# Segment sums with stacked 64-position blocks, one pair of the z projection moved into the first chunk, row statistics ahead of the front

## Chip, cores and metric

The kernel runs on one core of a Trainium2 chip. The metric is device time in microseconds, the median of several executions. A core has TensorE (PE: matmuls and transposes through its 128x128 array, with results in PSUM), VectorE (DVE), ScalarE (ACT: activation functions and scaled copies), GpSimd (POOL), SyncE (SP: issues DMAs here) and 16 DMA engines. Each engine runs its own instructions in order; semaphores tie them together.

## The reference, cut to what matters

A layer of a Mamba-2 mixer with a gated mixture of experts beside it, on x of 8 batches x 512 positions x 512:

```python
xn = layernorm(x)
zxbcdt = xn @ W_in                        # z 1024, xbc 1280, dt 16 columns
xbc = silu(causal_conv1d(xbc, conv_w, conv_b))      # 4 taps
dt = softplus(dt + dt_bias)
y = ssd(xbc_x, dt, A, B, C, D)            # 16 heads of 64, state 128
y = gated_rmsnorm(y, z, norm_w)           # y * silu(z), normalized
s = y @ W_out
g = silu(moe(xn))                         # 8 experts, top 2, and a shared one
out = x + s * g
```

Inside `ssd` every head h needs, for positions s <= l of one chunk, `exp(dA[s+1] + ... + dA[l])` with `dA = dt * A`: the exponential of a segment sum. The kernel works in chunks of 128 positions, so it needs a 128x128 table of segment sums for each head and chunk.

## The kernel before, in words

Three stages follow each other: the mixer (a loop over 8 batches, to about 750 us), the shared expert with the routing, and the experts with the output projection. The change touches the mixer alone.

Numbers are kept to nearly float32 precision by splitting an operand into a rounded part ("hi", type float32r) and the rest ("lo"): `project` runs three matmuls (hi x hi, hi x lo, lo x hi) for each of 4 slices of 128 rows of the contraction. One tile of 128 output columns x 512 positions is 12 matmuls. Two tiles are a pair, `p0` to `p8` (PAIRS = 9): `p0` to `p4` are the convolved columns (XP = 5), `p5` to `p8` are z. A pair fills one slot of 1024 columns of PSUM.

One batch on PE, in order (L511 to L588): `dtg` (dt and the router's logits), `p0`, the turned dt, `p1` to `p5`, `sums` (cumulated dA), `p6`, `front(0)`, `p7`, `p8`, then for each chunk c of 4: `off{c}` (C times state, not for c = 0), `new{c}` (B times decayed x, not for c = 3), `y{c}` (x against the decay table, and the turned `yoff`), `front(c+1)` and `turn_next(c)` (the next batch's normalized rows, transposed). For c = 3, `turn_next` goes ahead of `y3`.

`front(c)` on PE (L477) computes C^T B and turns B and x (`cb{c}`, `xt{c}`), then for two halves of 8 heads (`seg{c}0`, `seg{c}1`) the segment sums: the table `after_r` (1 where row > column) against `seg_rhs`, which holds for each head a 128x128 table of dA masked by `upto` (1 where row <= column). POOL makes `seg_rhs_hi` for a half in one operation (`masked`, L373), ACT makes `seg_rhs_lo` head by head (`masked`, L633). A half is 4 matmuls of 512 columns.

Around it: ACT exponentiates the sums in PSUM (L650) after copying `btok` (L647), which waits for DVE's `cbm`; DVE's `front` makes `cbm` (L833), `xdt` (L839), `decay` (L845, two halves, from the exponentials) and, for c > 0, `yoff` (`state_part`, L822). DVE then runs, per chunk: `state` (L870 or L872, from `new{c}`), `gate_y(c-1)` (y times silu(z), L829), `turned(c-1)` (lo part of the next batch's rows, L777), `ybuf` (L885, from `y{c}`), `front(c+1)`. POOL runs `xD` (`skip`, L382, behind `ybuf`), `xdec` (L394), the scaling of `state` (L398) and `masked(c+1)`, in this order by chunk. For `p5` to `p8` ACT writes silu into `zs` (L679). Exp and silu belong to different function tables of ACT; the change from one to the other shows as ACT_TABLE_LOAD.

DVE's `layernorm` of the batch after (L714: statistics, a Newton iteration for the inverse root, normalizing, which lets `turn_next` start) stands behind `front(0)`. Then come the choice of the two experts (L854 to L863) and chunk 0.

What sets the order of waits is the PSUM ring: slot names (`uses["D"]`) are dealt in order to three slots of 1024 columns, and a use may start when the use three places before it on this list has been taken (`wait_room`). Two small slots (`uses["S"]`) serve the rest. The front of chunk 0 stands ahead of `p7` (FRONT_AT = 7).

SP stores `ybuf` by chunk, loads the next x rows early in the batch, and in the last batch loads the shared expert's weights as soon as `p8` is full (L437, `load_shared`), over the input weights' place.

Of the kernel before, what the change touches and what calls it, by code (L numbers as in the profile page):

```python
# [30 lines left out]
P = 128  # L31
# [14 lines left out]
def program(nc, x, W_in, conv_w, conv_b, A, D, dt_bias, norm_w, W_out, gate_w, w_gate, w_up, w_down,  # L46
# [63 lines left out]
    with outer:  # L110
# [57 lines left out]
        with stage:  # L168
            sb = Region(free_at, SBUF_TO)

            def sem(name):
# [7 lines left out]
            after_r = sb("after_r", [P, P], F32R)  # L179
# [17 lines left out]
            dt_, dA, dA_lo, dt_in, u, w1, ln_w, tmp = [  # L197
                sb(n, [P, C, NHEADS]) for n in ("dt", "dA", "dA_lo", "dt_in", "u", "w1", "ln_w", "dt_tmp")]
            dA_hi = sb("dA_hi", [P, C, NHEADS], F32R)
            nothing = sb("nothing", [P, 8])  # L200
# [4 lines left out]
            seg_rhs = [sb(f"seg_rhs_{p}", [P, 2, HH, P], F32R) for p in ("hi", "lo")]  # L205
# [63 lines left out]
            seg_hi = sem("seg_hi")  # L269
            seg_lo = sem("seg_lo")  # L270
# [77 lines left out]
            def _(pool):  # L348
# [61 lines left out]
            def _(sp):  # L410
# [15 lines left out]
                def batch(b, last=False):  # L426
# [22 lines left out]
            def _(pe):  # L449
# [26 lines left out]
                with pe.Fori(0, B) as b:  # L476
                    def front(c):  # L477
# [13 lines left out]
                        for half in range(2):  # L491
                            name = f"seg{c}{half}"
                            wait_room(pe, b, name)
                            pe.wait_ge(seg_hi, b * 2 * C + 2 * c + half + 1)
                            pe.wait_ge(seg_lo, b * 2 * C + 2 * c + half + 1)
# [1482 lines left out]
```

## Time and profile before

| | us |
|---|---|
| median of 3 runs | 1809.24 (1809.2 to 1809.97) |
| the profiled execution | 1807.0 |
| its span, first to last instruction | 1805.1 |
| PE busy | 1742.0 (97%) |
| DVE busy | 1024.5 (57%) |
| ACT busy | 787.6 (44%) |
| POOL busy | 590.5 (33%) |
| TensorE clock granted, mean | 0.994 of full |

Times of rows are from the profiled execution. A timeline row groups neighbouring instructions of one form: start, length until the last one ends, engine, line, operation, what it writes and reads, shapes, count, and in brackets the idle time before it with what ended the idle time. Matmuls overlap in their records: one of 512 columns is shown as 0.39 us long, and the next one starts before it ends. A float32 matmul shows as more than one record.

### The profile page before, as it was taken

What the parts mean: (1) busy time and instruction counts of PE and PEld (TensorE: products, weight loads), DVE (VectorE), ACT (ScalarE), POOL (GpSimd) and SP (SyncE); (2) the same over time, 40 slices, a digit from 0 to 9 for tenths busy, and PEclk for the clock granted to TensorE, in tenths of its full rate; (3) what the DMA queues carried; (4) which work ended last, traced back from release to release, by engine and by line L of the source; (5) the groups of instructions that cost most, each with busy time, mean ns of one, the idle gap of its engine ahead of it and who ended that gap; (6) DMA issues with size and microseconds to landing.
All of it is one profiled execution on the core that took longest, in us unless ns stands there. A gap on an engine that the chain in (4) does not pass through costs nothing. (4 is left out here: it accounts for less than half of the span.)

```text
span 1805.1 us, 28655 instructions
## 1 busy us (share of the span) xinstructions
PE 1742.0 (97%) x9296; PEld 1453.8 (81%) x9297; DVE 1024.5 (57%) x1824; ACT 787.6 (44%) x1571; POOL 590.5 (33%) x686
## 2 busy tenths in 40 slices
PE   4999999999999999889999999899999999999999
PEld 3878787878787877678888888799999999987887
DVE  5777777777777687885333343333333333226776
ACT  3746565656565656612222232333333343332332
POOL 1252525242434343800000020333433334328651
PEclk9999999999999999999999999999999999999999
DMA  7321212030303032523433221723332332228996
GB/s 229 135 89 51 96 43 107 32 117 23 128 11 135 4 139 70 193 106 120 162 117 113 107 84 47 257 76 129 120 106 91 129 129 71 81 87 288 359 340 211
DMA packets 95764, 222.63 MB, mean 123 GB/s; under 512 B 18608, under 2 KB 30896, under 8 KB 91504
## 3 DMA queue, kind: packets, MB, share of 16 engines
q1 hardware_dynamic: 76144, 186.15, 28.2%
q0 software_dynamic: 10960, 35.92, 6.4%
q10 hardware_dynamic: 8624, 0.10, 0.3%
q8 instruction: 20, 0.33, 0.1%
q14 instruction: 16, 0.13, 0.0%
HBM read 139.04 MB, written 83.10 MB: 123 GB/s over the span
## 5 line engine op out<-in xcount | busy, mean ns | idle before, releaser
L457 PE MATMUL psD<-xnT_hi,w_in_hi 128*128 128x512 f32 x576 | 227.1, 394 | 1.6 <-DVE ybuf L885 1.6
L457 PE MATMUL psD<-xnT_hi,w_in_lo 128*128 128x512 f32 x576 | 225.2, 391 | 0.0
L457 PE MATMUL psD<-xnT_lo,w_in_hi 128*128 128x512 f32 x576 | 224.7, 390 | 0.0
L373 POOL TENSOR_TENSOR seg_rhs_hi<-upto,dA_hi 128x1024 fp32r<-128x1024 f32 x64 | 135.9, 2146 | 235.7 <-DVE dA_lo L812 235.7
L768 DVE SCALAR_TENSOR_TENSOR acc<-psD,cw,acc 128x511 f32<-128x511 f32 (+2 forms) x240 | 168.5, 743 | 28.3 <-ACT acc L625 24.7
L633 ACT ACTIVATE seg_rhs_lo<-upto,dA_lo 128x128 fp32r<-128x128 f32 x512 | 153.9, 396 | 0.0
L1605 PE MATMUL psG<-we_hi,xsT_hi 128*128 128x352 f32 x552 | 146.2, 346 | 5.4 <-issue 4.4
L1751 DVE TENSOR_TENSOR hid<-psG,gate 128x352 f32<-128x352 f32 x69 | 36.1, 524 | 201.2 <-ACT gate L1684 201.1
L1286 DVE TENSOR_TENSOR s_hid<-s_psG,s_gate 128x512 f32<-128x512 f32 (+1 forms) x48 | 33.2, 691 | 196.2 <-ACT s_gate L1226 195.9
L1605 PE MATMUL psG<-we_lo,xsT_hi 128*128 128x352 f32 x552 | 134.2, 324 | 0.0
L1605 PE MATMUL psG<-we_hi,xsT_lo 128*128 128x352 f32 x552 | 134.1, 324 | 0.0
L457 PEld LDWEIGHTS psD<-xnT_hi,w_in_hi 128*128 128x128 f32 x576 | 108.7, 189 | 26.4 <-DVE ybuf L885 4.5
L457 PEld LDWEIGHTS psD<-xnT_hi,w_in_lo 128*128 128x128 f32 x576 | 108.4, 188 | 23.0
L457 PEld LDWEIGHTS psD<-xnT_lo,w_in_hi 128*128 128x128 f32 x576 | 108.6, 189 | 21.9
L1684 ACT ACTIVATE gate<-psG 128x352 f32<-128x352 f32 x69 | 32.1, 465 | 215.4 <-PE psG L1605 215.4
L382 POOL TENSOR_TENSOR acc<-xbc,d_col 128x1024 f32<-128x1024 f32 x32 | 60.8, 1899 | 192.0 <-ACT xbc L662 100.8
L625 ACT ACTIVATE acc<-psD,cb,cw 128x512 f32<-128x512 f32 x80 | 57.9, 775 | 122.9 <-PE psD L457 122.1
L1565 POOL TENSOR_TENSOR tick<-tick 128x1 f32<-128x1 f32 x70 | 24.1, 344 | 255.0 <-PE psT L1590 252.0
L1879 PE MATMUL psY<-wo_hi,yT_hi 128*128 128x512 f32 x256 | 100.5, 392 | 4.8 <-DVE yT_lo L1919 2.7
L1879 PE MATMUL psY<-wo_hi,yT_lo 128*128 128x512 f32 x256 | 100.3, 392 | 0.0
L1879 PE MATMUL psY<-wo_lo,yT_hi 128*128 128x512 f32 x256 | 100.2, 391 | 0.0
L1605 PEld LDWEIGHTS psG<-we_lo,xsT_hi 128*128 128x128 f32 x552 | 96.9, 189 | 0.0
(247 smaller groups left out, 4233.3 us busy)
## 6 DMA issues: line engine op xcount, KB each, us to landing
expert_rows<-eo SPq DMA_DIRECT2D x69, 256.0 KB, 2.0
mixer_y<-ybuf SPq DMA_DIRECT2D x32, 512.0 KB, 2.6
s_y_in<-mixer_y SPq DMA_DIRECT2D x32, 512.0 KB, 3.3
y_raw<-mixer_y SPq DMA_DIRECT2D x32, 512.0 KB, 6.4
xrow<-_attn_hidden_states_dram SPq DMA_DIRECT2D x9, 1024.0 KB, 6.5
xn_rows<-xrow SPq DMA_DIRECT2D x8, 1024.0 KB, 4.7
xn_turned<-xnT_hi SPq DMA_DIRECT2D x8, 1024.0 KB, 8.4
xn_turned<-xnT_lo SPq DMA_DIRECT2D x8, 1024.0 KB, 10.3
```

Source lines behind the costliest of these rows:

```text
L373: g.tensor_tensor(seg_rhs[0][:, half], upto[:, :].unsqueeze(1).to_broadcast([P, HH, P]), by_head(dA_hi[:, c, hs].bitcast(F32), P), ALU.mul ...
L382: g.tensor_tensor(xD[:, :, :], xbc[:, 0:XT, c * P:(c + 1) * P], d_col[:, :].unsqueeze(2).to_broadcast([P, XT, P]), ALU.mult).then_inc(xD_d ...
L457: ins = t.matmul(dst, w[s][:, k, j * P:(j + 1) * P], xnT[m][:, k, :], start=(n == 0), stop=(n == 3 * KH - 1))
L625: ins = s.activation(acc[:, j % 2, i, :], ps(f"p{j}")[:, i * L:(i + 1) * L], ACT.Identity, bias=cb[:, ct:ct + 1], scale=cw[:, ct, TAPS - 1 ...
L633: ins = s.activation(seg_rhs[1][:, half, i, :], upto[:, :], ACT.Copy, scale=dA_lo[:, c, h:h + 1])
L768: ins = v.scalar_tensor_tensor(out=a, in0=ps(f"p{j}")[:, i * L:(i + 1) * L - sh], scalar=cw[:, ct, tap:tap + 1], in1=a, op0=ALU.mult, op1= ...
L1286: v.tensor_tensor(hid[part, j % 2, :], psG[part, j % 2, int(j < SF), :], gate[part, j % 2, :], ALU.mult).then_inc(hid_done, 1)
L1565: g.tensor_tensor(tick[:, 1:2], tick[:, 1:2], tick[:, 1:2], ALU.add).then_inc(tick_made, 1)
L1605: ins = t.matmul(psG[:, g, 0:I], xsT[a][:, k, :], we[slot][c][:, c0:c0 + I], start=(m == 0), stop=(m == 3 * KH - 1))
L1684: s.activation(gate[:, :], psG[:, 0, 0:I], ACT.Silu).then_inc(gate_done, 1)
L1751: v.tensor_tensor(hid[:, :], psG[:, 1, 0:I], gate[:, :], ALU.mult).then_inc(hid_done, 1)
L1879: ins = te.matmul(psY[:, t % 2, :], yT[t % 2][a][:, k * P:(k + 1) * P], wo[c][:, k, :], start=(m == 0), stop=(m == 3 * XT - 1))
```

## The change

1. Segment sums. A pair of stacked blocks of 64 positions: `dA_2[i]` holds on its partitions 0 to 63 the hi part, and on 64 to 127 the lo part, of block i (positions 64 i to 64 i + 63). Tables `upto_2`, `after_2[0]`, `after_2[1]` are stacked in the same way. `seg_rhs[0]` is 128 columns a head (block 0 counts for all later positions), made by POOL; `seg_rhs[1]` is 64 columns a head (block 1 counts for the positions of block 1 alone), made by ACT. PE runs for each group of 4 heads one matmul of 512 columns and one of 256, whose output is columns 64 to 127 of each head's 128.
2. Pair `p8` (LAST) leaves the dense pairs and runs in chunk 0, behind `front(1)` and `turn_next(0)`; ACT's silu of it stands behind its `front(1)`; DVE's `gate_y(0)` waits for it; the ring's order follows.
3. DVE's `layernorm` is cut in two: `statistics` ahead of `front(0)`, `normalize` behind it.
4. At the start, POOL makes six more tables by selects, and DVE combines them in three operations where one copy stood.

```diff
-            for j in range(PAIRS):
+            LAST = PAIRS - 1
+            for j in range(LAST):
                 if j == FRONT_AT:
                     front(0)
                 uses["D"].append(f"p{j}")
...
                     front(c + 1)
+                if c == 0:
+                    uses["D"].append(f"p{LAST}")
                 uses["S"].append(f"xn{c}")
...
+                g.affine_select(out=upto_low, in_=ones[:, :], compare_op=ALU.is_ge, fill=0.0,
+                                base=BLOCK, pattern=[[1, P]], channel_multiplier=-1).then_inc(halves_made, 1)
...
-                            g.tensor_tensor(seg_rhs[0][:, half], upto[:, :].unsqueeze(1).to_broadcast([P, HH, P]),
-                                            by_head(dA_hi[:, c, hs].bitcast(F32), P), ALU.mult).then_inc(seg_hi, 1)
+                            g.tensor_tensor(seg_rhs[0][:, half], upto_2[:, :].unsqueeze(1).to_broadcast([P, HH, P]),
+                                            by_head(dA_2[0][:, c, hs], P), ALU.mult).then_inc(seg_0, 1)
...
                     if last:
-                        wait_full(sp, b, f"p{PAIRS - 1}")
+                        wait_full(sp, b, f"p{LAST}")
                         load_shared(sp)
...
-                                for part in range(2):
-                                    ins = t.matmul(ps(name)[:, q * 512:(q + 1) * 512], after_r[:, :],
-                                                   seg_rhs[part][:, half, hs, :].rearrange("p h l -> p (h l)"),
-                                                   start=(part == 0), stop=(part == 1))
+                                to = ps(name)[:, q * 512:(q + 1) * 512]
+                                t.matmul(to, after_2[0][:, :], seg_rhs[0][:, half, hs, :].rearrange("p h l -> p (h l)"),
+                                         start=True, stop=False, skip_group_check=True)
+                                ins = t.matmul(to.rearrange("p (h l) -> p h l", l=P)[:, :, BLOCK:], after_2[1][:, :],
+                                               seg_rhs[1][:, half, hs, :], start=False, stop=True,
+                                               skip_group_check=True)
...
-                    for j in range(PAIRS):
+                    for j in range(LAST):
                         if j == FRONT_AT:
                             front(0)
+                        pair(j)
...
                             front(c + 1)
-                        if c + 1 < C:
                             turn_next(c)
+                        if c == 0:
+                            pair(LAST)
...
-                            ins = s.activation(seg_rhs[1][:, half, i, :], upto[:, :], ACT.Copy,
-                                               scale=dA_lo[:, c, h:h + 1])
-                        ins.then_inc(seg_lo, 1)
+                            ins = s.activation(seg_rhs[1][:, half, i, :], upto_2[:, 0:BLOCK], ACT.Copy,
+                                               scale=dA_2[1][:, c, h:h + 1])
+                        ins.then_inc(seg_1, 1)
...
                     for c in range(C):
                         if c + 1 < C:
                             front(c + 1)
+                        if c == 0:
+
+                            silu_z(LAST)
                         wait_full(act, b, f"xn{c}")
...
-                v.tensor_copy(after_r[:, :], after[:, :]).then_inc(w_lo, 1)
+                dve.wait_ge(halves_made, 6)
+                part = [xdt[:, i * P:(i + 1) * P] for i in range(5)]
+                v.tensor_tensor(upto_2[:, :], upto[:, :], part[0], ALU.max)
+                v.tensor_tensor(after_2[0][:, :], part[1], part[2], ALU.add)
+                v.tensor_tensor(after_2[1][:, :], part[3], part[4], ALU.mult).then_inc(w_lo, 1)
...
-                    v.tensor_tensor(dA_lo[:, :, :], dA[:, :, :], dA_hi[:, :, :].bitcast(F32), ALU.subtract
-                                    ).then_inc(dA_done, 1)
+                    for i in range(2):
+
+                        rows = slice(i * BLOCK, (i + 1) * BLOCK)
+                        v.tensor_copy(dA_2[i][0:BLOCK], dA_hi[rows].bitcast(F32))
+                        ins = v.tensor_tensor(dA_2[i][BLOCK:P], dA[rows], dA_hi[rows].bitcast(F32), ALU.subtract)
+                    ins.then_inc(dA_done, 1)
...
                         wait_taken(dve, b, f"y{c}")
+                        if c == 0:
+                            wait_taken(dve, b, f"p{LAST}")
...
+                    statistics(b + 2)
                     front(0)
-                    layernorm(b + 2)
+                    normalize()
```

## Rows read from the trace of the kernel before

**Rows 1.** Busy time by stretch, second batch: stretch, then each engine with counts, clock, DMA.

```profile
212.40:251.80 39.40, 39.40 (x179) 32.72 (x180) 25.19 (x46) 21.12 (x37) 5.66 (x3) 1.00 0.35 129
251.80:265.70 13.90, 13.90 (x68) 11.69 (x67) 10.80 (x32) 11.64 (x24) 5.62 (x3) 1.00 0.00 0
265.70:301.60 35.90, 34.93 (x258) 24.41 (x256) 30.71 (x51) 20.39 (x48) 22.57 (x11) 1.00 0.08 33
```

**Rows 2.** Timeline of PE, second batch.

```profile
212.39 0.50 PE L457 MATMUL psD<-xnT_hi,w_in_hi 128*128 128x512 f32 x1 [0.22 <-DVE ybuf L885]
...
254.82 0.39 PE L457 MATMUL psD<-xnT_hi,w_in_hi 128*128 128x512 f32 x1
...
265.70 1.88 PE L562 MATMUL psD<-xdec,btok 128*128 128x512 f32 x4
...
273.01 1.88 PE L553 MATMUL psD<-state,xbc 128*128 128x512 f32 x4
275.23 1.98 PE L562 MATMUL psD<-xdec,btok 128*128 128x512 f32 x4 [0.34 <-DVE decay L845]
...
285.84 1.98 PE L562 MATMUL psD<-xdec,btok 128*128 128x512 f32 x4 [0.41 <-POOL xdec L394]
...
301.61 0.50 PE L457 MATMUL psD<-xnT_hi,w_in_hi 128*128 128x512 f32 x1 [0.23 <-DVE ybuf L885]
```

**Rows 3.** Timeline of DVE, second batch, from the first front on.

```profile
252.30 0.29 DVE L833 TENSOR_TENSOR cbm<-psS,upto 128x128 f32<-128x128 f32 x1 [6.08 <-PE psS L485]
...
258.13 2.46 DVE L718 BATCH_NORM_STATS2 stats<-xrow 128x6 f32<-128x512 f32 x4
...
263.81 1.92 DVE L735 TENSOR_SCALAR xrow<-xrow,mv,rstd 128x512 f32<-128x512 f32 x4
...
267.02 0.17 DVE L863 COPY top<-best_b 128x4 f32 x1
267.62 1.23 DVE L872 COPY state<-psD 128x1024 f32<-128x1024 f32 x1 [0.43 <-PE psD L562]
...
273.95 2.35 DVE L845 TENSOR_TENSOR decay<-psD,cbm 128x1024 f32<-128x1024 f32 x2 [1.70 <-ACT psD L650]
...
277.35 1.21 DVE L870 TENSOR_TENSOR state<-psD,state 128x1024 f32<-128x1024 f32 x1
...
280.64 1.23 DVE L885 TENSOR_TENSOR ybuf<-psD,acc 128x1024 f32<-128x1024 f32 x1
...
283.49 2.35 DVE L845 TENSOR_TENSOR decay<-psD,cbm 128x1024 f32<-128x1024 f32 x2 [0.30 <-ACT psD L650]
...
287.86 1.22 DVE L870 TENSOR_TENSOR state<-psD,state 128x1024 f32<-128x1024 f32 x1 [0.88 <-PE psD L562]
```

**Rows 4.** Timeline of ACT, second batch, the front of chunk 1.

```profile
271.52 1.28 ACT L650 ACT_TABLE_LOAD   x1
272.82 1.93 ACT L650 ACTIVATE psD<-psD 128x1024 f32<-128x1024 f32 x2
```

**Rows 5.** Timeline of POOL, second batch, chunks 1 and 2.

```profile
274.97 1.90 POOL L398 TENSOR_TENSOR state<-state,ex 128x1024 f32<-128x1024 f32 x1 [0.21 <-PE psD L553]
...
283.80 1.91 POOL L394 TENSOR_TENSOR xdec<-xdt,ex 128x1024 f32<-128x1024 f32 x1
```

**Rows 6.** One line, L1605 (experts), 352 columns: ns min/median/max, first and last start.

```profile
L1605 PE MATMUL psG<-we_lo,xsT_hi x552: 317/323/495, 1145.9 to 1613.3; 128*128 128x352 f32 x184
```

**Rows 7.** Timeline of DVE at the start.

```profile
24.63 0.22 DVE L748 CAST after_r<-after 128x128 fp32r<-128x128 f32 x1
```

**Rows 8.** Timelines of SP and ACT, and median time to landing of x rows.

```profile
219.65 0.40 SPq L432 DMA_DIRECT2D xrow<-_attn_hidden_states_dram  x1
...
xrow<-_attn_hidden_states_dram SPq DMA_DIRECT2D x9, 1024.0 KB, 6.5
...
712.12 0.40 SPq L337 DMA_DIRECT2D ws_raw<-L_ffn_sw_gate_dram  x1
...
743.38 2.18 ACT L695 ACTIVATE ws_hi<-ws_raw 128x512 fp32r<-128x512 f32 x4
```

More of the change, by code:

```diff
@@ L178, in program @@
             dtg_raw = sb("dtg_raw", [P, KH, P])
-            after_r = sb("after_r", [P, P], F32R)
+            BLOCK = P // 2
+            upto_2 = sb("upto_2", [P, P])
+            after_2 = [sb(f"after_2{i}", [P, P], F32R) for i in range(2)]
             cw = sb("cw", [P, CT, TAPS])
@@ L196, in program @@
             dtgT = sb("dtgT", [P, L])
-            dt_, dA, dA_lo, dt_in, u, w1, ln_w, tmp = [
-                sb(n, [P, C, NHEADS]) for n in ("dt", "dA", "dA_lo", "dt_in", "u", "w1", "ln_w", "dt_tmp")]
+            dt_, dA, dt_in, u, w1, ln_w, tmp = [
+                sb(n, [P, C, NHEADS]) for n in ("dt", "dA", "dt_in", "u", "w1", "ln_w", "dt_tmp")]
             dA_hi = sb("dA_hi", [P, C, NHEADS], F32R)
+            dA_2 = [sb(f"dA_2{i}", [P, C, NHEADS]) for i in range(2)]
             nothing = sb("nothing", [P, 8])
@@ L204, in program @@
             ex = sb("ex", [P, 3, C, NHEADS])
-            seg_rhs = [sb(f"seg_rhs_{p}", [P, 2, HH, P], F32R) for p in ("hi", "lo")]
+            seg_rhs = [sb(f"seg_rhs_{i}", [P, 2, HH, n], F32R) for i, n in enumerate((P, BLOCK))]
             decay = sb("decay", [P, 2, HH, P])
@@ L268, in program @@
             dA_done = sem("dA_done")
-            seg_hi = sem("seg_hi")
-            seg_lo = sem("seg_lo")
+            halves_made = sem("halves_made")
+            seg_0 = sem("seg_0")
+            seg_1 = sem("seg_1")
             cbm_done = sem("cbm_done")
@@ L360, in _ @@
                                 base=0, pattern=[[-1, P]], channel_multiplier=1).then_inc(const_made, 1)
-                pool.wait_ge(const_made, 6)
+                upto_low, first_after, second_after, whole_after, over = (xdt[:, i * P:(i + 1) * P] for i in range(5))
+                g.affine_select(out=upto_low, in_=ones[:, :], compare_op=ALU.is_ge, fill=0.0,
+                                base=BLOCK, pattern=[[1, P]], channel_multiplier=-1).then_inc(halves_made, 1)
+                g.affine_select(out=second_after, in_=ones[:, :], compare_op=ALU.is_gt, fill=0.0,
+                                base=-BLOCK, pattern=[[-1, P]], channel_multiplier=1).then_inc(halves_made, 1)
+                g.affine_select(out=over, in_=ones[:, :], compare_op=ALU.is_gt, fill=0.0,
+                                base=BLOCK, pattern=[[-1, P]], channel_multiplier=1).then_inc(halves_made, 1)
+                pool.wait_ge(const_made, 6)
+                pool.wait_ge(halves_made, 3)
+                g.affine_select(out=upto_low, in_=upto_low, compare_op=ALU.is_ge, fill=0.0,
+                                base=-BLOCK, pattern=[[0, P]], channel_multiplier=1).then_inc(halves_made, 1)
+                g.affine_select(out=first_after, in_=after[:, :], compare_op=ALU.is_ge, fill=0.0,
+                                base=BLOCK - 1, pattern=[[0, P]], channel_multiplier=-1).then_inc(halves_made, 1)
+                g.affine_select(out=whole_after, in_=after[:, :], compare_op=ALU.is_ge, fill=1.0,
+                                base=-BLOCK, pattern=[[0, P]], channel_multiplier=1).then_inc(halves_made, 1)
                 pool.wait_ge(param_loaded, 16 * NPARAM)
@@ L519, in _, with pair @@
                     ins.then_inc(is_full("dtg"), 1)
-                    for j in range(PAIRS):
-                        if j == FRONT_AT:
-                            front(0)
+                    def pair(j):
                         first = ZT + 2 * j if j < XP else 2 * (j - XP)
@@ L529, in _ @@
                         ins.then_inc(is_full(f"p{j}"), 1)
+                    for j in range(LAST):
+                        if j == FRONT_AT:
+                            front(0)
+                        pair(j)
                         if j == 0:
@@ L668, in _, with silu_z @@
                             masked(0, j - (XP - 3))
-                    for j in range(XP, PAIRS):
+                    def silu_z(j):
+                        wait_full(act, b, f"p{j}")
+                        i = 2 * (j - XP)
+                        s.activation(zs[:, i:i + 2, :].rearrange("p t l -> p (t l)"), ps(f"p{j}"), ACT.Silu
+                                     ).then_inc(is_taken(f"p{j}"), 1)
+                    for j in range(XP, LAST):
                         if j == FRONT_AT:
@@ L676, in _ @@
                             act.wait_ge(rows_zeroed, 16 * SPARE)
-                        wait_full(act, b, f"p{j}")
-                        i = 2 * (j - XP)
-                        s.activation(zs[:, i:i + 2, :].rearrange("p t l -> p (t l)"), ps(f"p{j}"), ACT.Silu
-                                     ).then_inc(is_taken(f"p{j}"), 1)
+                        silu_z(j)
                     for c in range(C):
@@ L712, in then_read, with statistics @@
                     dve.wait_ge(own, n_own[1] + n_own[0])
-                def layernorm(n):
+                def statistics(n):
                     dve.wait_ge(x_loaded, n * 16)
@@ L737, in layernorm @@
                     ins.then_inc(ln_done, 1)
-                layernorm(1)
+                statistics(1)
+                normalize()
                 for k in range(KH):
```

6 lines of the change are left out of this document (4 added, 2 removed).

## The prediction

> **What bounds the kernel now.** The page's busy shares come first; they put TensorE (PE) far ahead of VectorE (DVE) and ScalarE (ACT). Such a share says that PE is loaded, not that it ends last everywhere. So I cut one batch (the second) into three stretches [rows 1]: the dense pairs up to `front(0)`, `front(0)` with the last two pairs, and the four chunks. PE is busy 39.40 of 39.40 us, 13.90 of 13.90 and, in the chunks, 34.93 of 35.90; DVE 25.19, 10.80 and 30.71. The dense stretch is PE's alone; in the chunks PE and DVE are both nearly full, and the order of the waits decides. One batch lasts 301.61-212.39 = 89.22 us [rows 2].
>
> Then the timelines. The next batch's `p0` waits for DVE's `ybuf` (L885) [rows 2], so the batch ends with DVE. From decay(1) at 273.95 on, DVE's waits are 0.30 us for ACT's exp(2) and 0.88 us for PE's `new2` [rows 3]. And `new2` had waited for POOL's `xdec(2)` [rows 2, 5], which follows `ybuf(1)` (280.64) by way of `skip(2)`. The chunks are a DVE chain with short trips through ACT, PE and POOL. A shorter matmul is worth its time only if it brings that chain forward.
>
> **The segment sums.** A 512-column matmul lasts 0.39 us and the next starts 0.227 us on: the 48 of two pairs take 265.70-254.82 = 10.88 us [rows 2]. A 352-column one lasts 0.323 [rows 6]: 0.066 less for 160 columns, 0.00041 us a column, so 256 columns come at 0.227-0.106 = 0.12 us. Of the eight matmuls of a `front` four shrink: 0.43 us, 1.7 a batch, 14 in eight. Bounds for one: 0.11 us (half) below, 0.23 (a full one) above, since its output leaves out every other 64 columns of PSUM, which no row of before does. I take 0.12: in the rows the length is what matters.
>
> The Trainium skill (PSUM — Partial Sum Buffer, the property table ahead of its first section) says that any non-contiguous access pattern slows matmuls significantly. No row here agrees or disagrees, as no matmul of before writes with gaps. This speaks against the edit; rival C is that mechanism.
>
> **The moved pair** takes 5.44 us [rows 2] in either place. On the old batch's clock:
> `p7` starts 0.43 earlier and only one pair follows, so `new0` is at 265.70-5.44-0.43 = 259.83. DVE is done with decay(0) at 258.13 [rows 3], the statistics having gone from behind it. They last 263.81-258.13 = 5.68 us and go into the gap of 6.08 ahead of `cbm(0)` [rows 3], 0.4 to spare (their x rows land by 219.65+6.5 = 226.2 [rows 8]). Normalize and the choice of experts take 267.19-263.81 = 3.38 [rows 3] and end at 261.5; DVE's copy of `state` is due 267.62-265.70 = 1.92 after `new0`, at 261.75. It just fits. Were the statistics left behind decay(0), DVE would be 5.4 us late.
> From `new0` to `off1` it was 273.01-265.70 = 7.31, now 6.88: `p8` starts at 266.71 and `off1` at 272.15, 0.86 sooner than before. Decay(1) came 273.95-265.70 = 8.25 after `new0`: now 268.08, and its end 2.27 later has 3.7 us of slack under `p8`, in which DVE idles.
> POOL scales the state 274.97-273.01 = 1.96 after `off1` starts and takes 1.90 [rows 2, 5]: to 276.0. DVE's `state(1)` goes at 276.05, before 277.35: a lead of 1.30. `gate_y(0)` now waits for the silu of `p8`: full at 272.2, in `zs` by 273.3, wanted at 277.2. `ybuf(1)` follows at 279.34, with the same lead. `new1` no longer waits for decay(1) (0.34 us [rows 2]), so `y1` is in time.
>
> **Two more table loads.** A change between silu and exp costs ACT 272.82-271.52 = 1.30 us [rows 4]. So far it stood ahead of exp(1). Now silu of `p8` runs between exp(1) and exp(2): one load back to silu, hidden under `p8`'s matmuls, and one between `btok(2)` and exp(2), in DVE's chain, since `btok` waits for `cbm`. Decay(2) starts at 283.49-1.30+1.30 = 283.49, as before: the lead is spent on the load. But before, DVE then waited 0.88 us for `new2`, and this wait goes. POOL keeps the lead: its `xdec(2)` ended at 285.71 [rows 5], now 284.4. `new2` waits for the first half of decay(2), 284.7, and is full at 286.8. Decay(2) and `yoff(2)` take 277.35-273.95 = 3.40 and end at 286.9. `state(2)` goes at 286.95 instead of 287.86: 0.9 us gained, and the rest of DVE's chain is the old one: exp(3) needs no load, `seg31` still waits for `ybuf(2)`, and PE, 0.3 us further ahead of DVE at the end, waits longer for `ybuf(3)`. So 0.9 of PE's 1.7 us comes through.
>
> The skill (ScalarE: Activation LUTs, "What ACT_TABLE_LOAD costs") puts a drain of 1.38 us beside each load of 1.283. The trace agrees with the load and not with the drain: exp starts 1.30 after the load does [rows 4]. It is rival D.
>
> **Small edits.** ACT's `masked` writes 64 columns for 128, at most as long as now; ACT waits there anyway. POOL's keeps its size. DVE's `dA_lo` becomes four operations on 64 partitions, +0.4 us ahead of conv(2), absorbed where conv(4) waits for ACT; if not, the statistics would be 0.4 late and use up their margin. At the start one copy of 0.24 us becomes three operations of that size [rows 7] ahead of `w_lo`, for which PE waits: +0.4 once (0 to 0.6). POOL's six selects end long before. In the last batch the loads of the shared weights wait for `p8`, 6.5 us later: issued at 718.7 for 712.12, landed 12 us on, wanted by ACT at 743.38 [rows 8]. Hidden; uncovered it would cost 6.5.
>
> **Sum.** 8 x (-0.9) + 0.4 = -6.8 us. The profiled execution took 1807.0 (span 1805.1 and 1.9 around it), so 1800.2; the median of the runs is 2.2 above it, 1809.24: 1802.4 us.
>
> **Rivals.**
> A, PE decides the chunks: the extra load is hidden and a batch gains the 1.7 of the sums and PE's waits of 0.34, 0.41 and 0.23 [rows 2], 2.7 us; 22 in all, 1788. Against it: DVE's 30.71 us of work and the load's place behind `btok`. Its half version, the load alone hidden, leaves the state's scaling of chunk 2 as the next limit: 1.4 a batch, 1798.
> B, no change: a gapped matmul costs as much as a full one (0.23). `off1` is at 273.0, the lead 0.45, decay(2) 0.85 late, `state(2)` at 287.85, and with the start's 0.4: 1809.6. For it: no row shows such an output. Any other link that is 0.9 us longer than I read it does the same.
> C, slower, by the gapped output: with x for one such matmul, the eight of fronts 0 and 1 cost the chain 8 x (x-0.12), so a batch loses 8 x (x-0.23). It decides (over 0.2%) from x = 0.29. At 0.46, twice a full one, that is 1.8 a batch: 1824. Against it: every length in the rows goes at the same rate.
> D, slower, by a tail of the load: exp(2) 1.36 later than I have it makes `state(2)` 0.45 later than before, 4 us in all with the start: 1813. Against it: the 1.30 above.
>
> **Chances.** Forecast 0.60 (gains 4 to 11, own range 1798 to 1805), A 0.10 with its half version, B 0.18, C 0.10, D 0.02. A measurement here can tell 0.2%, 3.6 us, from no change. Same is B and 0.04 of the forecast's low end, 0.22; slower C and D, 0.12; faster 0.66. The range holds the forecast, A's half version and B, 1797 to 1809.8; C, D and the full A, some 0.18, lie outside.
>
> **What would show it.** In the profile after: gapped matmuls 0.12 us apart; DVE idle 3.7 us ahead of `yoff(1)`; a load right ahead of exp(2), and DVE waiting 1.6 us for it; `new2` released by DVE's decay, no longer by POOL; `p0` waiting 0.7 for `ybuf`; a batch of 88.3 us. I am wrong if a batch is under 87.5 or over 89, if the statistics push `cbm(0)` back, or if the load sits elsewhere.

## The result, and the profile after

| | before | after |
|---|---|---|
| median, us | 1809.34 (1809.2 to 1809.97, 4 runs) | 1820.21 (1819.74 to 1822.49, 4 runs) |
| ratio | | 1.0063, interval 1.0051 to 1.0075 |
| profiled execution, us | 1807.0 | 1820.15 |
| its span, us | 1805.1 | 1818.4 |
| TensorE clock granted, mean | 0.994 | 0.992 |
| one batch, mean, third `ybuf` to third `ybuf`, us | 89.24 | 90.49 |

The change costs 10.9 us; 1802.4 was forecast, and the time is outside the range of 1797.0 to 1809.8. The loss is in the mixer. PE starts the next stage at 760.81 for 750.48, 10.33 us later, and 8 batches of 1.25 with 0.44 at the start make 10.4. In the profiled pair the later stages differ by 3 us more; the medians do not show that.

The stretches of the second batch, as in [rows 1] (stretch, then busy time of each engine with counts, clock, DMA):

```profile
215.37:254.80 39.43, 39.43 (x179) 32.75 (x180) 30.92 (x70) 20.26 (x37) 5.65 (x3) 1.00 0.34 129
254.80:268.70 13.90, 13.90 (x95) 11.00 (x93) 11.52 (x30) 10.78 (x24) 5.88 (x4) 1.00 0.00 0
268.70:305.90 37.20, 33.66 (x233) 24.47 (x231) 28.72 (x32) 21.46 (x50) 21.50 (x11) 1.00 0.08 32
```

The dense stretch is as long as before, with the statistics now in it (DVE busy 30.92 for 25.19). The middle one is cut at other instructions. In the last one PE is busy 33.66 of 37.20 us. Its timeline says whom it waits for, to be set beside [rows 2]:

```profile
263.04 1.88 PE L590 MATMUL psD<-xdec,btok 128*128 128x512 f32 x4
...
268.40 0.40 PE L522 MATMUL psD<-seg_rhs,after 128*128 128x512 f32 x1
268.63 0.28 PE L524 MATMUL psD<-seg_rhs,after 128*128 128x256 f32 x1
268.78 0.47 PE L522 MATMUL psD<-seg_rhs,after 128*128 128x512 f32 x1
...
288.56 1.98 PE L590 MATMUL psD<-xdec,btok 128*128 128x512 f32 x4 [0.88 <-DVE decay L893]
297.10 0.47 PE L522 MATMUL psD<-seg_rhs,after 128*128 128x512 f32 x1 [1.73 <-DVE ybuf L934]
305.85 0.50 PE L480 MATMUL psD<-xnT_hi,w_in_hi 128*128 128x512 f32 x1 [0.35 <-DVE ybuf L934]
```

The 256-column matmul with gaps in its output is followed after 0.12 to 0.15 us (forecast 0.12), and `new2` waits for DVE's decay and no longer for POOL. PE's long wait, 1.73 us, is for a `ybuf` of DVE. DVE, beside [rows 3]:

```profile
277.40 1.23 DVE L868 TENSOR_TENSOR yoff<-psD,ex 128x1024 f32<-128x1024 f32 x1 [3.55 <-PE psD L581]
279.47 1.22 DVE L919 TENSOR_TENSOR state<-psD,state 128x1024 f32<-128x1024 f32 x1 [0.84 <-POOL state L421]
280.62 1.67 DVE L877 TENSOR_TENSOR ybuf<-ybuf,zs 128x1024 f32<-128x1024 f32 x1
...
287.28 2.36 DVE L893 TENSOR_TENSOR decay<-psD,cbm 128x1024 f32<-128x1024 f32 x2 [1.70 <-ACT psD L679]
...
290.69 1.22 DVE L919 TENSOR_TENSOR state<-psD,state 128x1024 f32<-128x1024 f32 x1
291.82 2.92 DVE L877 TENSOR_TENSOR ybuf<-ybuf,zs 128x1024 f32<-128x1024 f32 x1
294.67 0.68 DVE L819 TENSOR_TENSOR xnT_lo<-psS,xnT_hi 128x512 fp32r<-128x512 f32 x1
295.41 0.06 DVE L822 MEMSET nothing<- 128x1 f32 x1
295.64 1.23 DVE L934 TENSOR_TENSOR ybuf<-psD,acc 128x1024 f32<-128x1024 f32 x1 [0.17 <-issue]
```

Lines L877 here and L829 in the kernel before are `gate_y`, y times silu(z). The same `gate_y` of 128x1024 is shown as 1.67 and as 2.92 us, with no wait in brackets. Before the change these two were 1.33 and 1.51:

```profile
278.48 1.33 DVE L829 TENSOR_TENSOR ybuf<-ybuf,zs 128x1024 f32<-128x1024 f32 x1
...
289.00 1.51 DVE L829 TENSOR_TENSOR ybuf<-ybuf,zs 128x1024 f32<-128x1024 f32 x1
```

and the two of the last chunk, 1.22, in both kernels. An instruction that is stretched is not an idle engine: no view of waits shows the loss. POOL beside them, first before, then after:

```profile
276.83 4.74 POOL L373 TENSOR_TENSOR seg_rhs_hi<-upto,dA_hi 128x1024 fp32r<-128x1024 f32 x2
...
287.52 4.74 POOL L373 TENSOR_TENSOR seg_rhs_hi<-upto,dA_hi 128x1024 fp32r<-128x1024 f32 x2
```

```profile
279.31 4.74 POOL L396 TENSOR_TENSOR seg_rhs<-upto,dA 128x1024 fp32r<-128x1024 f32 x2
...
289.91 3.75 POOL L396 TENSOR_TENSOR seg_rhs<-upto,dA 128x1024 fp32r<-128x1024 f32 x2
```

Two masked halves take 3.75 us or 4.74 here. Where POOL takes 4.74, `gate_y` is short; where POOL takes 3.75, `gate_y` takes 2.92. In each of these four meetings one of the two engines pays.

### The profile page after: what moved, and what is told of

Its sections match the earlier page's. It is cut to its first block and busy times, and to the rows that moved or that the text cites. A ratio compares the mean times of both kernels' runs of the same rounds, so it can differ in the third digit from the quotient of the medians.

```text
span 1818.4 us, 28737 instructions
## 1 busy us (share of the span) xinstructions
PE 1733.8 (95%) x9296; PEld 1450.0 (80%) x9297; DVE 1062.0 (58%) x1850; ACT 781.9 (43%) x1587; POOL 579.6 (32%) x692
## 5 line engine op out<-in xcount | busy, mean ns | idle before, releaser
L396 POOL TENSOR_TENSOR seg_rhs<-upto,dA 128x1024 fp32r<-128x1024 f32 x64 | 129.5, 2044 | 239.6 <-DVE dA L858 239.6
L662 ACT ACTIVATE seg_rhs<-upto,dA 128x64 fp32r<-128x64 f32 x512 | 126.3, 342 | 0.0
L893 DVE TENSOR_TENSOR decay<-psD,cbm 128x1024 f32<-128x1024 f32 x64 | 75.4, 1219 | 40.6 <-ACT psD L679 40.6
```

The source lines that it names most:

```text
L396: g.tensor_tensor(seg_rhs[0][:, half], upto_2[:, :].unsqueeze(1).to_broadcast([P, HH, P]), by_head(dA_2[0][:, c, hs], P), ALU.mult).then_i ...
L662: ins = s.activation(seg_rhs[1][:, half, i, :], upto_2[:, 0:BLOCK], ACT.Copy, scale=dA_2[1][:, c, h:h + 1])
L893: v.tensor_tensor(decay[:, half], ps(f"seg{c}{half}").rearrange("p (h l) -> p h l", l=P), cbm[:, :].unsqueeze(1).to_broadcast([P, HH, P]), ...
```

## The theory, and its rivals

**Theory L.** `gate_y` (DVE, both inputs in SBUF) and a POOL operation on SBUF of 128x1024 do not run at once. The one that starts first goes through, the other waits inside its own record. From the rows: the second of two POOL operations of 1.90 us starts 1.85 us after the first (3.75-1.90), and a waiting `gate_y` gets its turn 1.77 us after POOL's start, a figure fitted to one row (before: asked at 278.48, 1.33 long for an undisturbed 1.22, POOL's start at 276.83). With it, the other lengths beside a whole POOL operation follow:

| `gate_y` | asked at | POOL's operation under way since | 1.22 + wait | measured |
|---|---|---|---|---|
| before, chunk 2 | 289.00 | 287.52 | 1.51 | 1.51 |
| after, chunk 1 | 280.62 | 279.31 | 1.68 | 1.67 |
| after, chunk 2 | 291.82 | 289.91+1.85 = 291.76 | 2.93 | 2.92 |
| part 1 alone, chunk 1 | 281.67 | 279.77+1.85 = 281.62 | 2.94 | 2.93 |
| pause of one memset, chunk 2 | 293.68 | 293.67 | 2.98 | 2.97 |
| `gate_y` moved (e7), beside `skip` | 282.63 | 281.46 | 1.82 | 1.81 |

Before, both `gate_y` were asked for while POOL's first half ran, got in between the halves, and the second half waited. After, that of chunk 2 is asked for 0.06 us too late: the second half has begun.

The Trainium skill states this rule (SBUF — State Buffer, "Who interferes with whom"): a VectorE instruction with two SBUF inputs and a GpSimd instruction that reads SBUF use a shared read port, whoever issues first holds it for the whole instruction, and the other is blocked. The trace agrees, down to the operations from PSUM beside it (`yoff`, `state`, `decay`), which keep their 1.21 to 1.23 us. The measured detail is that `gate_y` goes 1.77 us after POOL's start, where POOL's record is 1.90 long.

**Rival W**: `gate_y` is slower for the work that runs beside it after the change, whatever its phase. **Rival T**: the two added table loads are the loss. **Rival S**: one part of the change (the segment sums, or the moved pair with the statistics) loses by its own mechanism.

## The experiments

In the table, "waits" is what the `gate_y` of chunks 1 and 2 of the second batch take above 1.22 us each, and the last column the batch less that: an estimate, as if each such wait went into the batch in full. It leaves out what other operations wait for the same reason. Ratios are to the kernel before on the same chip.

| run | median, us | ratio | batch | `gate_y`, chunks 1 and 2 | waits | batch less waits |
|---|---|---|---|---|---|---|
| before | 1809.34 | | 89.24 | 1.33, 1.51 | 0.40 | 88.84 |
| after | 1820.21 | 1.0063 (1.0051, 1.0075) | 90.49 | 1.67, 2.92 | 2.15 | 88.34 |
| e1_mask_pieces | 1807.36 | 0.9994 (0.9984, 1.0003) | 88.89 | 1.53, 1.37 | 0.46 | 88.43 |
| e2_p8_copy | 1805.78 | 0.9984 (0.9974, 0.9993) | 88.65 | 1.68, 1.51 | 0.75 | 87.90 |
| e3_segments_only | 1820.46 | 1.0067 (1.0049, 1.0085) | 90.63 | 2.93, 1.51 | 2.00 | 88.63 |
| e4_pair_and_statistics | 1822.87 | 1.0075 (1.0058, 1.0092) | 91.03 | 1.67, 2.92 | 2.15 | 88.88 |
| e6_pause | 1820.29 | 1.0071 (1.0052, 1.009) | 90.60 | 1.67, 2.97 | 2.20 | 88.40 |
| e10_longer_pause | 1808.76 | 0.9997 (0.9987, 1.0007) | 88.91 | 1.67, 1.22 | 0.45 | 88.46 |
| e11_segments_pieces | 1806.55 | 0.9984 (0.9975, 0.9994) | 89.05 | 1.50, 1.37 | 0.43 | 88.62 |
| e12_before_pieces | 1813.09 | 1.0022 (1.0013, 1.0032) | 89.77 | 1.22, 1.37 | 0.15 | 89.62 |
| e13_pieces_statistics_behind | 1855.07 | 1.025 (1.0233, 1.0268) | 94.89 | 1.53, 1.37 | 0.46 | 94.43 |
| e7_gate_in_wait | 1805.99 | 0.9984 (0.9975, 0.9994) | 88.56 | moved | | |
| e8_before_gate_in_wait | 1813.17 | 1.0027 (1.0017, 1.0036) | 89.67 | moved | | |
| e9_segments_gate_in_wait | 1811.7 | 1.0017 (1.0008, 1.0027) | 89.47 | moved | | |

**POOL's operation in pieces.** After, with POOL's half made by four operations of two heads:

```diff
-                            g.tensor_tensor(seg_rhs[0][:, half], upto_2[:, :].unsqueeze(1).to_broadcast([P, HH, P]),
-                                            by_head(dA_2[0][:, c, hs], P), ALU.mult).then_inc(seg_0, 1)
+                            for i in range(0, HH, 2):
+                                ins = g.tensor_tensor(seg_rhs[0][:, half, i:i + 2],
+                                                      upto_2[:, :].unsqueeze(1).to_broadcast([P, 2, P]),
+                                                      by_head(dA_2[0][:, c, hs.start + i:hs.start + i + 2], P), ALU.mult)
+                            ins.then_inc(seg_0, 1)
```

> The changed kernel, with POOL's masked operation of each half cut into four of two heads each, same work and same semaphores. Theory L (DVE and POOL hold a common SBUF path one instruction at a time, so gate_y, with both inputs in SBUF, waits out a POOL operation of 1.9 us): the longest gate_y falls from 2.92 us to 1.8 or less, the one of chunk 1 stays within 1.2 to 1.8, the batch goes from 90.5 us to about 89.3, the median to about 1811. Rival T (the two added table loads are the whole loss): gate_y's length is no cause, the batch stays at 90.5 us and the median at 1820 (or more, by POOL's 12 extra operation starts in each chunk).

Measured 1807.36 us, a little below what was expected: 13 us come back, though POOL does more. Its timeline (masked, both halves) and DVE's `gate_y` of chunk 2:

```profile
287.08 5.59 POOL L397 TENSOR_TENSOR seg_rhs<-upto,dA 128x256 fp32r<-128x256 f32 x8
```

```profile
288.55 1.37 DVE L880 TENSOR_TENSOR ybuf<-ybuf,zs 128x1024 f32<-128x1024 f32 x1
```

The eight pieces take 5.59 us for 3.75 to 4.74, and `gate_y` waits for one piece at most. PE pays for them elsewhere (1.04 us for POOL's `seg_rhs` at 281.60, 0.68 for `xdec` at 285.39), and still the batch is 1.60 us shorter. It fits L. It does not settle the matter, since POOL's work was changed too.

**The table loads.** After, with ACT's function for `p8` Copy in place of Silu, so that no change of tables is added; the z columns of `p8` are not activated, which changes the output:

```diff
-                        s.activation(zs[:, i:i + 2, :].rearrange("p t l -> p (t l)"), ps(f"p{j}"), ACT.Silu
+                        s.activation(zs[:, i:i + 2, :].rearrange("p t l -> p (t l)"), ps(f"p{j}"),
+                                     ACT.Copy if j == LAST else ACT.Silu
```

> The changed kernel with ACT's Copy in place of Silu for the moved pair alone, so that zs holds z and not silu(z) for two of eight tiles (the output differs); it takes away the two added table loads of each batch. Rival T: the batch goes to 89.2 us or less, because exp(2) comes 1.3 us sooner, and nothing else need change; median 1810. Theory L: exp(2) comes 1.3 us sooner too, but the state sum then waits for POOL's scaling (0.6 us later than DVE would be), and gate_y of chunk 2 starts in the first half of POOL's masked operation instead of the second, waiting 0.6 us in place of 1.7: batch 88.8 us, median about 1807. The length of gate_y tells the two apart: it stays 2.92 under T and falls to about 1.9 under L.

Measured 1805.78 us, 14.4 less than after. Taken alone this would have pointed at rival T. The lengths of `gate_y` say otherwise: that of chunk 2 fell from 2.92 to 1.51 (about 1.9 was expected under L):

```profile
285.11 4.73 POOL L396 TENSOR_TENSOR seg_rhs<-upto,dA 128x1024 fp32r<-128x1024 f32 x2
```

```profile
286.58 1.51 DVE L878 TENSOR_TENSOR ybuf<-ybuf,zs 128x1024 f32<-128x1024 f32 x1
```

Decay(2) comes 1.40 us sooner behind `ybuf(1)` (2.85 us for 4.25), but DVE then waits 0.87 us for `new2`, so that `gate_y` is asked for only 0.44 us sooner (8.35 us behind `ybuf(1)` for 8.79). POOL's first half stands 6.88 us behind `ybuf(1)` in both kernels. These 0.44 us put `gate_y` back beside POOL's first half. Of the 1.84 us that a batch became shorter, 1.40 are the two `gate_y`'s, and 0.44 are left for the loads. So the added loads are part of what brings `gate_y` of chunk 2 into the collision in this kernel; the next runs show that it also comes without them.

**The parts alone.** Part 1 alone (the pair and the statistics where they were before), and parts 2 and 3 alone (segment sums as before):

```diff
 # e3, against after
-            for j in range(LAST):
+            for j in range(PAIRS):
...
-                        if c == 0:
-                            pair(LAST)
...
-                    statistics(b + 2)
                     front(0)
+                    statistics(b + 2)
                     normalize()
```

```diff
 # e4, against after
-                                t.matmul(to, after_2[0][:, :], seg_rhs[0][:, half, hs, :].rearrange("p h l -> p (h l)"),
-                                         start=True, stop=False, skip_group_check=True)
...
+                                for part in range(2):
+                                    ins = t.matmul(ps(name)[:, q * 512:(q + 1) * 512], after_2[0][:, :],
+                                                   seg_rhs[part][:, half, hs, :].rearrange("p h l -> p (h l)"),
+                                                   start=(part == 0), stop=(part == 1))
```

> The kernel before with part 1 alone (stacked segment sums with gapped output); pair and row statistics are where they were. Theory D (DVE's chain decides the chunks): of the 1.7 us of PE work saved in a batch only the 0.4 us of front(0), ahead of chunk 0, comes through; batch 88.8 us, with 0.4 us lost at the start a median of 1806.5. Rival P (PE decides): batch 87.5 us, median 1796. Rival C of the prediction (a gapped output is slow): slower than 1809.

> The kernel before with parts 2 and 3 alone (moved pair, statistics ahead of the front), segment sums as before. Theory L plus the table loads: what made the changed kernel slower is all here, and off1 comes 0.9 us later than there, so the batch is 91.2 us and the median about 1826. Rival C (gapped output is the loss): back at 1809 or below.

Measured 1820.46 and 1822.87 us. The first missed its expectation by 14 us: it had left theory L out, and it is hit though its kernel has no added loads, so rival T isn't the whole. The second came out near its own (a batch of 91.03 us for 91.2). Each part alone loses as much as both together, so the loss isn't a sum over parts, and rival S falls. In e3 it is the `gate_y` of chunk 1 that is hit, in e4 that of chunk 2. DVE and POOL in e3:

```profile
280.54 1.22 DVE L910 TENSOR_TENSOR state<-psD,state 128x1024 f32<-128x1024 f32 x1
281.67 2.93 DVE L868 TENSOR_TENSOR ybuf<-ybuf,zs 128x1024 f32<-128x1024 f32 x1
```

```profile
279.77 3.75 POOL L394 TENSOR_TENSOR seg_rhs<-upto,dA 128x1024 fp32r<-128x1024 f32 x2
```

**A pause on POOL.** After, with memsets of a spare tile between POOL's two masked halves: one, then four.

```diff
                                             by_head(dA_2[0][:, c, hs], P), ALU.mult).then_inc(seg_0, 1)
+                            if c and not half:
+                                g.memset(pause[:, :], 0.0)                      # e6
...
+                                for i in range(4):
+                                    g.memset(pause[:, 2 * i:2 * i + 2], 0.0)    # e10
```

> The changed kernel with one more operation on POOL, a memset of 8 columns of a tile that nobody reads, between the two halves of its masked operation in chunks 1 to 3 of each front's making. It adds work and takes none away. In the changed kernel gate_y of chunk 2 asks at 291.82 and POOL's second half began at 291.79. Theory L: with the second half some 0.1 us later gate_y gets the path first and takes 1.2 to 1.6 us, not 2.92; POOL's second half waits instead; batch 89.1 us, median 1809. Rival T (table loads are the loss) and any theory by which gate_y is slow because of the amount of POOL work: batch 90.5 us or more, median 1820 or more.

Measured 1820.29 us, `gate_y` 2.97. The expectation missed, and the reason is a length:

```profile
293.61 0.11 POOL L400 MEMSET pause<- 128x8 f32 x1
293.67 1.90 POOL L397 TENSOR_TENSOR seg_rhs<-upto,dA 128x1024 fp32r<-128x1024 f32 x1
```

```profile
293.68 2.97 DVE L880 TENSOR_TENSOR ybuf<-ybuf,zs 128x1024 f32<-128x1024 f32 x1
```

The memset moved the second half by some 0.05 us (it starts 1.90 us after the first, at 291.77, for 1.85), and `gate_y` was still asked for 0.01 us behind it. (The expectation had the second half of after at 291.79; the rows give 291.76, so 0.06 us had to be covered and not 0.03.) That told neither for L nor for W. Hence a longer one:

> After, with four POOL memsets of 2 columns (about 0.25 us of POOL's time together) between the two masked operations of chunks 1 to 3; POOL does slightly more work and nothing is taken away. Theory L (gate_y and a POOL operation of 128x1024 can't run at once, and the one that starts first goes first): gate_y of chunk 2 is asked for only 0.01 to 0.03 us after POOL's second half begins; now it is asked for before, and starts at once: gate_y(1) 1.2 to 1.6 us and not 2.92, POOL's second half late by about 1 us, batch 89.1 (88.8 to 89.5), 1809 us (1806 to 1812). Rival (gate_y is slower in after for the work that POOL does beside it at any phase): gate_y(1) stays at 2.9, batch 90.5, 1820.

Measured 1808.76 us, as expected under L; 11.4 us come back for memsets of 0.2 us that only add work. DVE, then POOL:

```profile
288.09 1.22 DVE L923 TENSOR_TENSOR state<-psD,state 128x1024 f32<-128x1024 f32 x1
289.22 1.22 DVE L881 TENSOR_TENSOR ybuf<-ybuf,zs 128x1024 f32<-128x1024 f32 x1
```

```profile
289.15 0.20 POOL L401 MEMSET pause<- 128x2 f32 x4
289.30 2.89 POOL L397 TENSOR_TENSOR seg_rhs<-upto,dA 128x1024 fp32r<-128x1024 f32 x1
```

`gate_y`, asked for 0.08 us ahead of POOL's half, takes 1.22 us, and POOL's half 2.89. Asked for 0.06 us behind it (after), it takes 2.92 and POOL 1.90. The work of both engines is the same but for the memsets, and the added table loads are all there; W and T fall, and L is shown.

**What the parts are worth without the collision.** Part 1 alone in pieces (e11); before in pieces (e12); all of it in pieces, with part 3 undone (e13).

```diff
 # e12, against before
-                            g.tensor_tensor(seg_rhs[0][:, half], upto[:, :].unsqueeze(1).to_broadcast([P, HH, P]),
+                            for i in range(0, HH, 2):
+                                ins = g.tensor_tensor(seg_rhs[0][:, half, i:i + 2],
...
 # e13, against e1 (e11 is e3 with the pieces of e1)
-                    statistics(b + 2)
                     front(0)
+                    statistics(b + 2)
                     normalize()
```

> Part 1 alone (stacked segment sums; pair p8 and the statistics where they were), with POOL's masked operation in pieces of 2 heads. Theory L: gate_y(0) falls from 2.93 to 1.3 to 1.6, which takes 1.4 us out of the batch, and part 1's earlier off1 is no longer lost: batch 88.8 (88.4 to 89.3), 1806 us (1802 to 1810). If this is below the same pieces in the kernel before by more than 3.6 us, part 1 is worth something by itself. Rival (part 1 alone brings nothing, its gapped matmuls cost what they save): level with the kernel before in pieces.

> Before, with POOL's masked operation in pieces of 2 heads. Theory L: no gate_y of before sat out a whole POOL operation (1.33 and 1.51 us), so little is to be had; POOL's pieces need some 0.9 us more a half: batch 89.2 (88.9 to 89.6), 1809 us (1806 to 1812). Rival (pieces are better in any kernel, and their gain in after says nothing of a collision): 13 us faster here too, 1796.

> After with POOL's masked operation in pieces of 2 heads, and part 3 undone: the statistics stand behind front(0) again. The prediction's step (without part 3 DVE would be 5.4 us late at state(0), since p8 no longer covers them): the state's copy comes 5 us after new0 is full, batch 93 to 94.3, 1850 us (1840 to 1850). Rival (decay(0) and the statistics move forward with the front, so that only some of it shows): batch 90 to 91, 1820.

e11 gave 1806.55 us, as expected. e12 gave 1813.09, over its range: pieces make the kernel before slower by 4 us, so their gain in after was not a virtue of pieces. They hurt there because POOL ends later (5.62 us for the two halves of chunk 2, for 4.74). PE's second half of the segment sums waits for the last pieces, ACT's second exponential waits for PE, and DVE's second decay for that:

```profile
283.76 0.50 PE L502 MATMUL psD<-seg_rhs_hi,after_r 128*128 128x512 f32 x1 [0.25 <-POOL seg_rhs_hi L374]
...
284.99 1.01 ACT L653 ACTIVATE psD<-psD 128x1024 f32<-128x1024 f32 x1 [0.44 <-PE psD L502]
```

The row of DVE's two decays of this front is 2.58 us long for 2.35, though each is 1.22 long: here the gap between two grouped operations is an ordinary wait. `xdec(2)` is late too, and DVE waits 1.18 us for `new2` in place of 0.88.

e13 gave 1855.07, over its range of 1840 to 1850. The copy of `state` starts 277.86-270.70 = 7.16 us after `new0`, for 1.92 in the kernel before: 5.24 late, where the prediction said 5.4.

```profile
270.70 1.88 PE L593 MATMUL psD<-xdec,btok 128*128 128x512 f32 x4
```

```profile
277.86 1.22 DVE L924 COPY state<-psD 128x1024 f32<-128x1024 f32 x1
```

A batch is 6.0 us longer than e1's, but it is not the 5.4 that come through. PE waits 3.48 us for this copy, and then its matmuls of 512 and 256 columns take 0.64 us a pair for 0.35, since the granted clock is at the lower of its two levels, 1.2 GHz, up to 284.6 (the second row is one stretch as in [rows 1], with the clock, 0.50, behind POOL's busy time):

```profile
279.36 0.77 PE L525 MATMUL psD<-seg_rhs,after 128*128 128x512 f32 x1 [3.48 <-DVE state L924]
```

```profile
279.00:283.00 4.00, 3.64 (x13) 3.29 (x14) 2.54 (x4) 2.52 (x4) 2.71 (x2) 0.50 0.00 0
```

In the second batch the segment sums of chunk 1 start 3.73 us later behind `new0` than in e1, and from there to `off1` PE takes 9.90 us for 7.38. So the term was right and the sum near it was luck: part of the delay is absorbed, and the clock costs 2.5 us that nobody had put in.

What the parts are worth depends on the order around them. Part 1 alone is worth 0.2 us a batch by the last column (e3, 88.63 for 88.84), 0.2 with `gate_y` moved (e9 for e8), but 0.72 in pieces (e11, 89.05, for e12, 89.77). There the medians are 6.5 us apart, more than the 3.6 that e11's expectation had set for "worth something by itself". Parts 2 and 3 alone gain nothing by the last column (88.88); all together gain 0.4 to 0.5 by it (88.34 to 88.46), 0.88 in pieces (e1 for e12) and 1.11 with `gate_y` moved (e7 for e8). All without the added loads is at 87.90.

**`gate_y` in another place.** After, before and part 1 alone, with `gate_y(0)` and `(1)` behind `xdt(2)` and `(3)`, where DVE waits for ACT, and `gate_y(2)` behind `ybuf(3)`:

```diff
                                         ).then_inc(is_taken(f"xt{c}"), 1)
+                        if c >= 2:
+                            gate_y(c - 2)
...
                             turned(c)
-                            gate_y(c - 1)
                         elif c:
-                            gate_y(c - 1)
                             turned(c - 1)
...
+                    gate_y(C - 2)
                     gate_y(C - 1)
```

> The changed kernel with gate_y(0) and gate_y(1) of DVE put behind xdt(2) and xdt(3), where DVE waits for exp (1.7 and 0.3 us), and gate_y(2) behind ybuf(3). Theory D (DVE's order decides): state, turned and ybuf follow each other, ybuf(2) comes 2.9 us sooner, the end of the batch 3.4 us sooner; batch 87.0 to 87.5 us, and then PE decides; median 1792 to 1797. If instead POOL or ACT set the pace of the chunks, the batch stays above 89 us, median above 1808.

> The kernel before with the same move of gate_y and nothing else. PE has about 1.2 us of waits in a batch there, so by theory D it gains that at most: batch 88.0 to 88.5 us, median 1799 to 1803. It sets what the change is worth once the gate is out of the way: the difference to the run with the changed kernel.

> Part 1 alone (stacked segment sums) with the same move of gate_y. Under theory L its loss (gate_y of chunk 1 at 2.93 us) goes away, and part of the 1.7 us of PE work comes through: batch 87.3 to 88.0 us, median 1793 to 1799. If the move of the pair is worth something, this is slower than the changed kernel with gate_y moved.

Measured 1805.99, 1813.17 and 1811.7 us: all three missed their expectations, by 9 to 13 us. The first is 14 us below after, but 1792 to 1797 was expected. The collision went elsewhere. POOL and PE in e7:

```profile
281.46 1.90 POOL L405 TENSOR_TENSOR acc<-xbc,d_col 128x1024 f32<-128x1024 f32 x1 [0.28 <-DVE ybuf L934]
283.32 2.88 POOL L417 TENSOR_TENSOR xdec<-xdt,ex 128x1024 f32<-128x1024 f32 x1
```

```profile
286.33 1.98 PE L590 MATMUL psD<-xdec,btok 128*128 128x512 f32 x4 [1.45 <-POOL xdec L417]
```

`gate_y`, asked for at 282.63, now gets in between `skip` and `xdec`; `xdec` pays 0.98 us, and `new2`, which needs it, waits 1.45. In the kernel before, where `gate_y` had cost only 0.40 above its own length, `xdec` takes 2.88 us too and the same move loses 4.5 us. Part 1 alone (e9) shows the same 2.88 and a wait of 1.45, and is 9 us below e3, which lacks the move.

## Why the prediction was wrong

By its own steps, the second batch, as distances from its `p0` (212.39 before, 215.37 after), in us:

| step | before | forecast | after |
|---|---|---|---|
| `new0` | 53.31 | 47.44 | 47.67 |
| `off1` | 60.62 | 59.76 | 60.12 |
| `state(1)` | 64.96 | 63.66 | 64.10 |
| `ybuf(1)` | 68.25 | 66.95 | 67.66 |
| decay(2) | 71.10 | 71.10 | 71.91 |
| `state(2)` | 75.47 | 74.56 | 75.32 |
| `ybuf(2)` | 79.01 | 78.10 | 80.27 |
| next `p0` | 89.22 | 88.33 | 90.48 |

**The step that failed** is "`state(2)` goes at 286.95 instead of 287.86: 0.9 us gained, and the rest of DVE's chain is the old one". Up to `state(2)` a gain of 0.15 was left; from `state(2)` to `ybuf(2)`, where nothing was changed, the way took 4.95 us for 3.54. All 1.41 of it is `gate_y(1)`: 2.92 for 1.51. I carried its old length over as if it belonged to the operation. It belonged to the moment at which POOL's masked half started. The lengths 1.33, 1.51 and 1.22 of one operation of one shape stood in the trace of before, as did POOL's 4.74 us for two operations of 1.90, and I didn't ask what they were. The cost of changing the phase was no rival of mine either; the nearest is the last sentence of rival B (a link that is 0.9 us longer than I read it), which names no link and ends at no change.

**The size of the smaller terms.** The forecast of 88.33 and the measured 90.48 differ by 2.15. Of this 1.41 are `gate_y(1)`, and 0.27 come through of the 0.34 of `gate_y(0)` (1.67 for 1.33, the same cause). `state(1)` is 0.44 later than worked out. The load ahead of exp(2) costs the chain some 0.1 more: I took 1.30, from the load's start to exp's, but exp(1) already started 1.59 us behind `btok` with a load and exp(2) 0.17 without one in the trace of before (271.23 to 272.82, 282.18 to 282.35), which is 1.42. The rest, under 0.1, goes the other way. The prediction's list of DVE's waits also lacks one of 0.30 us for exp(3) (294.25 in the trace of before); it is 0.29 after, and nothing hangs on it.

Of the 0.44, 0.23 are there at `new0`. The first matmul of `p7` now follows one of 256 columns, and takes 0.34 us until the next starts, for the 0.23 that it took before and in e4, where the sums are whole:

```profile
257.27 0.28 PE L524 MATMUL psD<-seg_rhs,after 128*128 128x256 f32 x1
257.44 0.50 PE L480 MATMUL psD<-xnT_hi,w_in_hi 128*128 128x512 f32 x1
257.78 0.39 PE L480 MATMUL psD<-xnT_lo,w_in_hi 128*128 128x512 f32 x1
```

So `p7` takes 263.04-257.44 = 5.60 us and not 5.44, and the last 256-column matmul 0.17 and not 0.12. Another 0.13 come between `new0` and `off1`: `p8` starts 6.89 us after `new0`, for 6.88 worked out, but, behind transposes, takes 5.56 us. The last 0.08 lie between `off1` and `state(1)`. These are tenths in the right place to matter, but the forecast with the 0.36 at `off1` alone would have been 88.7 a batch. The start cost 0.44, as forecast (0.4): PE's `dtg` starts at 25.64 for 25.20.

**What held.** The gapped matmuls come at 0.12 to 0.15 us, so rivals B and C fall by their mechanism. The statistics fit ahead of the front (`cbm(0)` waits 0.18 us for PE, DVE had just ended them), and without part 3 `state(0)` is 5.24 us late (forecast 5.4). DVE idles 3.55 us ahead of `yoff(1)` (3.7). The second load stands right ahead of exp(2), and DVE waits 1.70 for it (1.6):

```profile
284.56 0.28 ACT L676 ACTIVATE btok<-psS 128x128 f32<-128x128 f32 x1 [3.56 <-DVE cbm L881]
284.86 1.28 ACT L679 ACT_TABLE_LOAD   x1
286.15 1.93 ACT L679 ACTIVATE psD<-psD 128x1024 f32<-128x1024 f32 x2
```

Exp starts 1.29 us after the load does: no tail, rival D falls. The wait of `p0` for `ybuf` is 0.35 us and not 0.7. The loads of the shared weights, issued at 728.13 for 712.12, stayed hidden: ACT takes the weights up at 753.71 for 743.38, 10.33 us later like everything behind the mixer. Normalizing, which was to take 1.92 us, takes 3.67, beside POOL's masked halves of chunk 1, which run from 259.66 on; in e13, where POOL is idle at that moment, it takes 1.92. So this `tensor_scalar` collides too. The copy of `state` comes 3.15 us after `new0` for 1.92, and the margin that the forecast saw at `state(0)` is gone; under `p8` there is room for it, and `p8` starts as forecast:

```profile
261.12 3.67 DVE L772 TENSOR_SCALAR xrow<-xrow,mv,rstd 128x512 f32<-128x512 f32 x4
...
266.19 1.23 DVE L921 COPY state<-psD 128x1024 f32<-128x1024 f32 x1
```

Without the collision of `gate_y(1)` (e10, e1) the change brings 0.3 us a batch in place of 0.9 and is level with before: 0.9997 and 0.9994. The fastest that keep the reference's output are e7 and e11, both 0.9984 of before (0.9975 to 0.9994), 2.7 and 2.4 us below it. Both are new versions: part 1 alone in pieces (e11) needs neither the moved pair nor the moved statistics.

## What to carry to other kernels

Where one shape of one operation on DVE or POOL has several lengths in a trace, it may be waiting inside its record, and its length must not be carried over to a new schedule: look at what the other engine does at that moment. (A row that groups several operations can be long for another reason, a wait between them, as in e12.) In this kernel a pause that shifts DVE against POOL by less than 0.15 us gained 11 us, more than the whole change was to save; take these waits out before judging a part, and judge a part against a kernel that differs in nothing else. And when each part alone loses what all lose together, look for one place that all of them shift.

## What was unexpected of the hardware

- 0.14 us of phase (asked 0.08 ahead, or 0.06 behind) turns a DVE operation of 1.22 us into one of 2.92, with no idle time shown; the other way, POOL's 1.90 becomes 2.89.
- Operations with one input in PSUM run beside POOL unhurt (1.21 to 1.23 us); those with both in SBUF, and a `tensor_scalar` from SBUF to SBUF, do not.
- POOL's two halves in eight pieces cost 4.61 us undisturbed (e12, chunk 1) for 3.75, and 5.59 with one turn of DVE among them: 0.58 a piece, against 0.47 for a quarter of 1.90. It was the better choice in after, where it avoids a blocked DVE, and the worse one in before.
- The first 512-column matmul of a pair holds up the next by 0.34 us and not 0.23 when it stands behind the gapped 256-column matmuls (`p7`) or behind transposes (`p8`). It is not the 256 columns alone: within the segment sums a 512-column matmul behind one of 256 is followed after 0.23 (256.32 to 256.55 in after). The cause is open.
- After a wait of 3.48 us in e13 PE's matmuls ran at half the rate, at a granted clock of 0.50, for some 5 us.
- A matmul that leaves out every other 64 columns of its output in PSUM goes at the rate of its columns: 0.12 to 0.15 us for 256.
